# Routing results kept in SBUF, gathers two batches ahead, and a second Gelu pass in place of a cast

## The edit

In routing, the row numbers of the slots and the gaps between the two best logits are written to tiles that stay in SBUF, and their DRAM copies with stores and loads are gone. In the projection stage the gates of all batches are computed once at the start, GpSimd gathers the rows of batch b + 2 by the kept row numbers, and x's load waits no more for the gathers. In the last stage ScalarE writes Gelu twice, in f32 and in the rounded type, and VectorE's cast is gone.

```diff
--- before.py
+++ after.py
@@ routing, SyncE
-                def store_gaps(i):
-                    eng.wait_ge(slots_ready, i + 1)
-                    eng.sem_inc(passed_sp, 1)
-                    eng.dma_start(k["gaps"][ds(i, 1)].rearrange("o p n -> (o p) n"), gap[:]).then_inc(gaps_stored, 16)
...
-                eng.wait_ge(rows_known, 1)
-                eng.dma_start(k["slots"].rearrange("i p n -> p i n"), row_i[:]).then_inc(slots_stored, 16)
...
@@ routing, VectorE
-                    eng.wait_ge(gaps_stored, 16 * (i + 1))
-                    eng.tensor_tensor(gap[:], top[:, 1, :], top[:, 0, :], ALU.subtract)
+                    eng.tensor_tensor(k["gap"][:, ds(i, 1), :].rearrange("p o t -> p (o t)"), top[:, 1, :], top[:, 0, :], ALU.subtract)
...
-                eng.tensor_copy(row_i[:].rearrange("p i n -> p (i n)"), row_of[:]).then_inc(rows_known, 1)
+                eng.tensor_copy(k["row_i"][:], row_of[:])
@@ projections, SyncE
-                    eng.dma_start(slots[h][:], own(k["slots"], 2 * TT)).then_inc(slots_loaded[h], 16)
-                    eng.dma_start(gap[h][:], own(k["gaps"], TT)).then_inc(x_loaded[h], 16)
                     eng.dma_start(x[h][:], k["y0"][ds(2 * i + h, 1)].rearrange("o (t p) d -> p (o t) d", p=P)
                                   ).then_inc(x_loaded[h], 16)
...
                     eng.wait_ge(z_ready, b + 1)
-                    eng.wait_ge(e_gathered[h], 16 * 2 * TT * (i + 1))
                     eng.sem_inc(passed_sp, 1)
                     load(i + 1, h)
@@ projections, GpSimd
-                def gather(i, h, tiles):
-                    if tiles.start == 0:
-                        eng.wait_ge(slots_loaded[h], 16 * (i + 1))
-                        eng.sem_inc(passed_pool, 1)
+                def gather(b, tiles):
+
+                    if tiles.start == 0 and b >= 2:
+                        eng.wait_ge(summed, b - 1)
                     for t in tiles:
                         for j in two:
-                            eng.indirect_dma_start(e_row[h][j][:, t, :], None, k["e_rows"],
-                                                   bass.IndirectOffsetOnAxis(slots[h][:, 2 * t + j:2 * t + j + 1], 0)
-                                                   ).then_inc(e_gathered[h], 16)
+                            at = (b * TT + t) * 2 + j
+                            eng.indirect_dma_start(e_row[b % 2][j][:, t, :], None, k["e_rows"],
+                                                   bass.IndirectOffsetOnAxis(k["row_i"][:, at:at + 1], 0)
+                                                   ).then_inc(e_gathered[b % 2], 16)
...
-                def body(b, i, h, next, after):
-
+                def body(b, h, next, after):
                     if after:
-                        gather(i + 1, h, range(0, TT // 2))
+                        gather(b + 2, range(0, TT // 2))
                     if next:
                         root(b + 1)
                     if after:
-                        gather(i + 1, h, range(TT // 2, TT))
+                        gather(b + 2, range(TT // 2, TT))
...
-                each_batch(eng, body)
+                for b in range(B):
+                    body(b, b % 2, b + 1 < B, b + 2 < B)
@@ projections, ScalarE
-                    if after:
-                        gate_odds(b + 2, i + 1, h)
...
-                for h in two:
-                    gate_odds(h, 0, h)
+                eng.activation(odds[:], k["gap"][:].rearrange("p i t -> p (i t)"), ACT.Exp).then_inc(odds_ready, 1)
@@ projections, VectorE
-                    eng.wait_ge(odds_ready, b + 1)
-                    step(eng.tensor_scalar(gate[h][:, 0, :], odds[h][:], 1.0, None, ALU.add))
-                    step(eng.reciprocal(gate[h][:, 0, :], gate[h][:, 0, :]))
+                    eng.wait_ge(x_loaded[h], 16 * (i + 1))
                     eng.wait_ge(e_gathered[h], 16 * 2 * TT * (i + 1))
...
+                eng.wait_ge(odds_ready, 1)
+                step(eng.tensor_scalar(gate[:, 0, :], odds[:], 1.0, None, ALU.add))
+                step(eng.reciprocal(gate[:, 0, :], gate[:, 0, :]))
+                step(eng.tensor_tensor(gate[:, 1, :], gate[:, 0, :], odds[:], ALU.mult))
                 mix(0, 0, 0)
@@ last stage, TensorE
-                        eng.wait_ge(hid_sb, FC * b + f + 1)
+                        eng.wait_ge(hid_high, FC * b + f + 1)
@@ last stage, ScalarE
-                        eng.activation(hid[:, f, :], up_bank[f % 2][:], ACT.Gelu_apprx_sigmoid, bias=k["b1"][:, f:f + 1]
-                                       ).then_inc(hid_sb, 1)
+                        for dst in (hid, hid_hi):
+                            last = eng.activation(dst[:, f, :], up_bank[f % 2][:], ACT.Gelu_apprx_sigmoid, bias=k["b1"][:, f:f + 1])
+                        last.then_inc(hid_high, 1)
@@ last stage, VectorE
-                        eng.wait_ge(hid_sb, FC * b + f + 3)
-                        eng.tensor_copy(hid_hi[:, f, :], hid[:, f, :]).then_inc(hid_high, 1)
-                        eng.wait_ge(hid_high, FC * b + f + 1)
+                        eng.wait_ge(hid_high, FC * b + f + 3)
                         eng.tensor_tensor(hid_lo[:, f, :], hid[:, f, :], hid_hi[:, f, :].bitcast(F32), ALU.subtract
                                           ).then_inc(hid_split, 1)
```

More of the change, by code:

```diff
@@ L475, in stage_route @@
         key = m.sb("key", [P, T2])
-        gap = m.sb("gap", [P, T2])
         lgT = [m.sb(f"lgT{h}", [NE, S]) for h in two]
@@ L485, in stage_route @@
         row_of = m.sb("row_of", [P, PAIRS * 2 * T2])
-        row_i = m.sb("row_i", [P, PAIRS, 2 * T2], I32)
         slot_i = m.sb("slot_i", [P, PAIRS, T2, 2], I32)
@@ L513, in stage_route @@
         slots_ready, slots_kept = m.sem("slots_ready"), m.sem("slots_kept")
-        rows_known = m.sem("rows_known")
         zeroed, counts_known, tails_stored = m.sem("zeroed"), m.sem("counts_known"), m.sem("tails_stored")
         y0_stored = [m.sem(f"y0_stored{h}") for h in two]
-        gaps_stored, slots_stored = m.sem("gaps_stored"), m.sem("slots_stored")
         scattered = m.lasting_sem("scattered")
@@ L570, in body @@
                         store_mask(i - 1, True)
-                        store_gaps(i - 1)
                     if next:
@@ L591, in _ @@
                 store_mask(PAIRS - 1, False)
-                store_gaps(PAIRS - 1)
                 eng.wait_ge(counts_known, 1)
@@ L597, in _ @@
                                   ).then_inc(tails_stored, 16)
-                eng.wait_ge(rows_known, 1)
-                eng.dma_start(k["slots"].rearrange("i p n -> p i n"), row_i[:]).then_inc(slots_stored, 16)
                 for h in two:
                     eng.wait_ge(y0_stored[h], 16 * (PAIRS + 1))
-                eng.wait_ge(gaps_stored, 16 * (PAIRS + 1))
                 eng.wait_ge(mask_stored, 16 * (PAIRS + 1))
-                eng.wait_ge(slots_stored, 16)
                 eng.wait_ge(tails_stored, 16 * (NE + 1))
@@ L984, in _ @@
                 eng.tensor_copy(base[:], k["region"][:, 0, :]).then_inc(constants, 1)
-                eng.sem_inc(gaps_stored, 16)
                 step = Chain(eng, dve)
@@ L1306, in stage_qkv @@
         e_row = [[m.sb(f"e_row{h}{j}", [P, TT, D]) for j in two] for h in two]
[L1307 to L1310, removed]
+        odds, gate = m.sb("odds", [P, B * TT]), m.sb("gate", [P, 2, B * TT])
         stats, mv = m.sb("stats", [P, TT, 6]), m.sb("mv", [P, TT, 2])
@@ L1327, in stage_qkv @@
         x_loaded = [m.sem(f"x_loaded{h}") for h in two]
-        slots_loaded = [m.sem(f"slots_loaded{h}") for h in two]
         e_gathered = [m.lasting_sem(f"e_gathered{h}") for h in two]
@@ L1366, in load @@
                 def load(i, h):
-                    own = lambda table, width: table[ds(i, 1), :, h * width:(h + 1) * width].rearrange("o p n -> (o p) n")
-                    eng.dma_start(slots[h][:], own(k["slots"], 2 * TT)).then_inc(slots_loaded[h], 16)
-                    eng.dma_start(gap[h][:], own(k["gaps"], TT)).then_inc(x_loaded[h], 16)
                     eng.dma_start(x[h][:], k["y0"][ds(2 * i + h, 1)].rearrange("o (t p) d -> p (o t) d", p=P)
@@ L1449, in _ @@
                 for h in two:
-                    gather(0, h, range(TT))
+                    gather(h, range(TT))
                 root(0)
-                each_batch(eng, body)
+                for b in range(B):
+                    body(b, b % 2, b + 1 < B, b + 2 < B)
             @block.tensor
@@ L1507, in modulate @@
                         last.then_inc(xT_sb, 1)
-                def gate_odds(b, i, h):
-                    eng.wait_ge(x_loaded[h], 32 * (i + 1))
-                    eng.activation(odds[h][:], gap[h][:], ACT.Exp).then_inc(odds_ready, 1)
                 def body(b, i, h, next, after):
@@ L1546, in _ @@
             def _(eng):
-                steps = 5
+                steps = 3
                 def mix(b, i, h):
-                    step = Chain(eng, dve, 2 + steps * b)
```

(20 more changed lines are left out.)

## The computation

```python
# layer 1: mixture of experts
probs = jax.nn.softmax(h_flat @ router_w, axis=-1)
gates, idx = jax.lax.top_k(probs, TOPK)              # TOPK = 2
gates = gates / gates.sum(-1, keepdims=True)
...
y = jnp.einsum('ned,ne->nd', eout, combine)
x = x + y.reshape(x.shape)
...
# layer 2: transformer block
x = _ln(src) * (1.0 + scale) + shift
q = (x @ Wq + bq) ...                                # k and v likewise
...
x = x + (ctx @ Wo + bo)
h = _ln(x) * g2 + beta2
ff = _gelu2(h @ W1 + b1) @ W2 + b2                   # _gelu2(x) = x * sigmoid(1.702 * x)
return x + ff
```

## Baseline

| What | Value |
| --- | --- |
| median of 3 runs | 1887.48 us (1887.13 to 1890.65) |
| profiled execution | 1887.79 us, span 1886.0 us |
| busy: TensorE, VectorE, ScalarE, GpSimd | 85%, 79%, 66%, 47% |
| 716 to 898 us (projection stage): TensorE, VectorE, ScalarE, GpSimd busy | 94.55, 99.53, 72.59, 101.50 us |
| 716 to 898 us: granted clock, share of the DMA engines | 0.74, 0.69 |
| 1612 to 1886 us (last stage): TensorE, VectorE, ScalarE, GpSimd busy | 233.52, 189.00, 78.85, 79.60 us |
| 1612 to 1886 us: granted clock, share of the DMA engines | 0.92, 0.16 |

### Profiler output for the unedited kernel

The page is one execution under the profiler, slowest core; times in us unless marked ns, Lnnn a source line. Parts: engine busy times, 40 slices in busy tenths (PEclk is TensorE's granted clock), DMA queues, the critical chain, the costliest instruction groups (busy, mean ns, idle before and its releaser), DMA issues. The chain is left out here.

```text
span 1886.0 us, 38458 instructions
## 1 busy us (share of the span) xinstructions
PE 1597.9 (85%) x10427; PEld 1304.1 (69%) x10427; DVE 1482.8 (79%) x3399; ACT 1238.0 (66%) x2362; POOL 890.6 (47%) x652
## 2 busy tenths in 40 slices
PE   5754299999999993656499999999999999698988
PEld 3332299999999992545367777777777777487877
DVE  4785388888888883655399999999999999477785
ACT  2576166666666661444399999999999999223231
POOL 2257300000000004565488998989899987123232
PEclk9786599999999996877699999999999999799999
DMA  2545567666766654776798888888888886112110
GB/s 61 206 158 190 197 207 228 218 210 223 231 222 213 217 176 132 234 231 213 215 281 270 262 269 258 269 260 266 268 259 270 259 260 191 48 34 58 42 45 23
DMA packets 290433, 371.37 MB, mean 197 GB/s; under 512 B 66773, under 2 KB 176278, under 8 KB 289878
## 3 DMA queue, kind: packets, MB, share of 16 engines
q1 hardware_dynamic: 283990, 353.95, 60.3%
q0 software_dynamic: 6400, 16.92, 2.7%
HBM read 301.76 MB, written 69.03 MB: 197 GB/s over the span
## 5 line engine op out<-in xcount | busy, mean ns | idle before, releaser
L1882 ACT ACTIVATE att_probs<-att_negated,att_neg_max 128x512 f32<-128x512 f32 x512 | 373.1, 729 | 24.9 <-DVE att_neg_max L1929 24.9
L1938 DVE TENSOR_TENSOR att_pT_lo<-att_pT_bank,att_pT_hi 128x512 fp32r<-128x512 f32 x512 | 351.2, 686 | 0.4 <-ACT att_pT_hi L1890 0.3
L1426 POOL DMA_INDIRECT qkv_e_row<-scratch_e_rows,qkv_slots x64 | 64.4, 1007 | 554.0 <-DMA qkv_slots<-scratch_slots 537.3
L1836 PE MATMUL att_pT_bank<-kept_ident,att_probs 128*128 128x128 f32 x2048 | 307.8, 273 | 0.0
L1890 ACT CAST att_pT_hi<-att_pT_bank 128x512 fp32r<-128x512 f32 x512 | 296.1, 579 | 7.0 <-PE att_pT_bank L1836 1.4
L1836 PEld LDWEIGHTS att_pT_bank<-kept_ident,att_probs 128*128 128x128 f32 x2048 | 256.4, 141 | 43.7 <-issue 0.7
L1827 PE MATMUL att_score_bank<-att_qk 128*128 128x512 f32 x512 | 241.5, 472 | 25.2 <-DMA att_qk<-scratch_qk_rows 22.4
L1235 ACT ACTIVATE moe_hid<-moe_up_bank,moe_b 128x256 f32<-128x256 f32 x312 | 131.1, 471 | 173.8 <-PE moe_up_bank L1193 163.7
L1848 PE MATMUL att_mix_bank<-att_pT_hi,att_v 128*33 128x512 f32 x512 | 222.9, 435 | 1.1 <-ACT att_mixed L1896 1.1
L1848 PE MATMUL att_mix_bank<-att_pT_lo,att_v 128*33 128x512 f32 x512 | 202.5, 396 | 0.0
L1207 PE MATMUL moe_down_bank<-moe_w_hi,moe_hid_hi 128*128 128x256 f32 x624 | 182.3, 292 | 11.2 <-DVE moe_hid_lo L1272 11.1
(11 more groups left out here) (346 smaller groups left out, 4133.2 us busy)
## 6 DMA issues: line engine op xcount, KB each, us to landing
moe_w<-in_L_cond_exp_w_dram SPq DMA_DIRECT2D x78, 1024.0 KB, 7.1
attention_ahead_bias<-in_fside_Bx16xSxS_dram SPq DMA_DIRECT2D x64, 1024.0 KB, 5.9
att_bias<-in_fside_Bx16xSxS_dram SPq DMA_DIRECT2D x64, 1024.0 KB, 6.1
att_qk<-scratch_qk_rows SPq DMA_DIRECT2D x384, 64.0 KB, 5.1
moe_x<-scratch_x_slots SPq DMA_DIRECT2D x39, 256.0 KB, 2.7
scratch_e_rows<-moe_out SPq DMA_DIRECT2D x39, 256.0 KB, 2.1
scratch_v_rows<-qkv_v_parts SPq DMA_DIRECT2D x8, 1056.0 KB, 9.3
att_v<-scratch_v_rows SPq DMA_DIRECT2D x128, 66.0 KB, 4.7
```

Of the source, the lines that this page charges most:

```text
L1426: eng.indirect_dma_start(e_row[h][j][:, t, :], None, k["e_rows"], bass.IndirectOffsetOnAxis(slots[h][:, 2 * t + j:2 * t + j + 1], 0)).then ...
L1836: last = eng.transpose(pT_bank[s % 4][:, c * P:(c + 1) * P], probs[s % 4][:, c * P:(c + 1) * P], k["ident"][:])
L1882: eng.activation(probs[s % 4][:], negated[s % 4][:], ACT.Exp, bias=neg_max[s % 4][:], scale=-1.0).then_inc(probs_ready, 1)
L1938: eng.tensor_tensor(pT_lo[j % 2][:, :, cols], pT_bank[s % 4][:].rearrange("p (c q) -> p c q", q=P), pT_hi[j][:, :, cols].bitcast(F32), ALU ...
```

## Measured

The edit saved 1.6% of the run time.

The kernel after takes 1857.56 us (median of four runs, 1854.63 to 1864.47), against 1888.44 us (1887.13 to 1890.65) for the kernel before on the same chip: a ratio of 0.9841, with an interval of 0.9811 to 0.987. It is 31 us faster; 44 were forecast.

The account below looks back on a forecast made before the run. Waits were taken to set the pace: GpSimd's for slots in the projection stage, TensorE's for the heads' low part in the last. 1887.5 - 22 - 22 = 1843.5 us; predicted 1843, range 1828 to 1862.

Parts of the forecast that it names:

- two equal halves: Projection stage and last stage: each was forecast to give 22 us, taking 1887.5 to 1843.5 us.
- TensorE's waits of about 3 us for the low part of the heads: Last stage: TensorE waits 18.5 us in six records while VectorE works off casts and subtractions; forecast to go.
- Seven waits: Last stage: seven TensorE waits of about 3 us for the heads' low part go, 21 us.
- the clock: Last stage: TensorE's clock is lower after a wait for the heads; perhaps 5 us comes back.
- The second Gelu: Last stage: ScalarE's pair of Gelus needs at most 1.38 us and just fits chunks 1.37 us apart.
- the chain of z: Last stage: the z chain and ScalarE's tight pace together give back about 4 us.
- GpSimd's waits of 4.1 us for the slots: Projection stage: six waits for the slots' DMA, 24.4 us, go; gathers start about 4 us earlier.
- GpSimd's own loop: Projection stage: gathers, root, split and add are the next limit, so 3.3 us for each of six batches counts.
- VectorE's waits for gathered rows: Projection stage: VectorE waits 28.4 us; forecast that the rows lie there before it asks.
- The other side: ScalarE's pair loses 32 us over 64 chunks against 21 gained, projection gains only 5: about 1893 us; chance of slower 0.04.
- The dropped stores: Routing stage: the stores no longer made were counted as nothing.

## Looking back

### Why the prediction's range held and half of its sum did not

- **The whole.** Forecast were 1843 us, a range of 1828 to 1862, and a gain of 44 us in two equal halves, one in the projection stage and one in the last. Measured were 1857.56 us, 31 less than before. The halves are not equal: with the last stage's part alone (ScalarE writes Gelu twice, VectorE's cast is gone) the kernel took 1863.27 us against 1887.42, with the routing and projection part alone 1883.46. The time lies in the range because the range reached down to a gain of 25 us, which the last stage nearly fills by itself; that is width, not a right account of the projection stage.
- **The main cause of the gain: VectorE's cast in the last stage is gone.** It was forecast that TensorE's waits of about 3 us for the low part of the heads would go, because VectorE has less per hidden chunk. They did: the stage fell from 251.3 to 227.2 us. With the cast put back on VectorE into a tile that nobody reads, 17.5 of these 24.1 us came back in the trace, and the kernel took 1873.57 us. The term was forecast at 22 us and measured 24.
- **Its parts.** Seven waits were counted, 21 us; there were six, 18.5 us, and all six went. For the clock 5 us were allowed, and 7.7 came back: the output projections took 29.5 us and then 21.8. The loss was uneven. Behind a wait of 3.1 us the same 24 matmuls took 5.5 us in two batches (granted clock 0.50, the 1.2 GHz level), 4.65 in two (0.63) and 3.1 in two (1.00, 2.4 GHz). Some 2 us more came from small waits that the forecast did not count.
- **The second Gelu.** It was forecast that two Gelus of at most 1.38 us just fit the chunks' pace of 1.37 us and, with the chain of z, give back about 4 us. The up matmuls took 4.4 us longer, 99.6 for 95.2, and TensorE's weight loads waited for ScalarE 0.4 us at most: the term was about right.
- **The step that failed: the projection stage.** The forecast read GpSimd's waits of 4.1 us for the slots as the cost of loading slots from DRAM, took GpSimd's own loop for the next limit, and counted 22 us. The batches' work did end 20.8 us sooner (ScalarE takes the last tile of q and k out of TensorE's accumulator at 885.1, before at 905.9), though VectorE's waits for gathered rows, forecast to go, fell only from 28.4 to 25.9 us. But the limit of the stage was the stores of q and k. With nothing else running they kept the DMA engines busy by half (share 0.49 to 0.50 at 143 to 160 GB/s), and one issue stream carries them all. Of what the compute won, the tail gave back two thirds: 39.7 us from that last tile to the first scores of attention, where it was 27.2. The part was worth about 4 us.
- **What shows it.** With the change in place and the DRAM tensor of q and k laid out so that each store is one block of 128 rows, such stores went out at 381 GB/s and share 1.01, the tail fell to 19.8 us and the kernel to 1841.38 us. The same in the kernel before gave 1866.46 us and made the waits for slots shrink from 24.4 to 3.8 us with the loads of the slots still there. So most of the wait for slots was a place in the queue behind slow stores. Halving what SyncE has to issue, with ScalarE issuing the other half, left the share near 0.5, and the kernel took 1871.99 us.
- **The other side.** The strongest way to a slower kernel had two conditions: ScalarE's pair 0.5 us late on each chunk, and a projection stage bound by its stores that gains 5 us only. The second came true, almost to the number; the first didn't.
- **Routing.** The dropped stores counted nothing, and the projection stage began 1.9 us sooner in one pair of traces; in the kernel with the routing and projection part alone it began at 719.0, as before.
- **Left open.** Attention, whose code is unchanged, took longer from its first to its last scores in all kernels with the projection part: 667.5 to 668.3 us, against 663.3 to 664.9 in those without. Heads are stored every 20.87 us and not 20.8. That is some 3 us of loss, which no run here explains.

### What to carry to other kernels

A wait for a small load in a queue full of stores may be the stores' cost: before moving the small data into SBUF, look at the share of the DMA engines and the rate while only the stores run. A share stuck at one half with large rows can mean that the shape of the transfer keeps engines out, and a change of the DRAM layout can be worth more than the removed load (23 us against 4 here). When TensorE is what waits for an engine with a backlog, moving part of that backlog elsewhere can be worth more than the wait, since the clock may have fallen in it: 7.7 us here on top of 18.5.

### What the runs showed of the hardware that was not expected

- The same 256 KB store of 128 rows of 2 KB runs at 143 to 160 GB/s when its DRAM side is 8 blocks of 16 rows, and at 381 GB/s when it is one block. The issuing engine feels it too: in the kernel after, the median issue of a high part of q or k took 1.12 us on SyncE, and 0.43 us with whole blocks; the issue of the 512 KB store behind them (x3, the stage's other output) took 4.8 to 9.3 us, and 0.4 to 1.2 us with whole blocks.
- Issuing such stores from ScalarE cost it up to 7.80 us for four, in the middle of its stream, while the DMA engines ran no faster.
- A wait of 3.1 us in front of the output projection did not always cost clock: the 24 matmuls behind it ran at a granted clock of 0.50 in two batches, 0.63 in two and 1.00 in two, in 5.5, 4.65 and 3.1 us.
- VectorE's cast of a 128x512 tile took 0.42 us in 50 of 64 cases. In the 14 in which GpSimd worked on the rotation at the same time it took about 1.0 us seven times and 2.1 us seven times.
